# Routing of two mixture-of-experts layers: marks and slot keys in place of index one-hots

### What is the reference?

```python
scores = jax.nn.softmax(flat @ Wr + router_bias, axis=-1)      # 64 experts
topk_scores, topk_idx = jax.lax.top_k(scores, K)               # K = 4
topk_scores = topk_scores / topk_scores.sum(-1, keepdims=True)
eid = topk_idx.reshape(-1); w = topk_scores.reshape(-1); tok = jnp.repeat(jnp.arange(N), K)
oh = jax.nn.one_hot(eid, E, dtype=jnp.int32)
pos = (jnp.cumsum(oh, axis=0) * oh).sum(-1) - 1
valid = pos < CAP                                              # CAP = 64
xb = jnp.zeros((E, CAP, Dx), x.dtype).at[eid, pos].set(flat[tok], mode='drop')
h = jax.nn.silu(jnp.einsum('ecd,edh->ech', xb, Wg)) * jnp.einsum('ecd,edh->ech', xb, Wu)
yb = jnp.einsum('ech,ehd->ecd', h, Wd)
y = yb[eid, jnp.minimum(pos, CAP - 1)] * (w * valid)[:, None]
out = jnp.zeros((N, Dx), x.dtype).at[tok].add(y)               # plus a shared expert
```

### What does the change do?

The index one-hots and the sums over them go. Where they stood, four best logits are overwritten in place by a mark (match-and-replace); the marks are the choices. A slot is made as a key, larger for smaller slots, and the top eight of the keys of a token give its four slots. The one-hots of block and place are 16-bit throughout, with the 32 columns innermost, against two patterns that GpSimd writes once after the scan. The weights are picked in the first eight steps of the experts by comparing keys. The counts move one or more pieces forward among the shared expert's pieces, layer 0's row table from the eighth piece to the fifth, and GpSimd multiplies three early pieces instead of five. Cut to its core, with `best` preset to 1.0, `behind` a 16-bit tile of its own, and the exponentials taken of `best`:

```diff
-EARLY_H = 5, 1
+EARLY_H = 3, 1
...
-CONSTS = 9
-SKIP = float(1 << 20)
+CONSTS = 8
+KEY = {E0: 8192, E1: 16384}
+REPLACED = 2.0
...
-        row_high = sb("row_high", [P, KT])
+        row_high = sb("row_high", [P, KT], BF16)
+        best = sb("best", [P, TILES, 8])
...
+        iota_pk = sb("iota_pk", [P, P, KT], BF16)
+        iota_jk = sb("iota_jk", [P, BLOCKS, KT], BF16)
...
-        part_f = sb("part_f", [P, 2, KT])
-        place_hot = sb("place_hot", [P, KT, P], BF16)
-        block_hot = sb("block_hot", [P, KT, BLOCKS], BF16)
-        block_rows = sb("block_rows", [P, KT, 2, BLOCKS], BF16)
+        part_f = sb("part_f", [P, 2, KT], BF16)
+        place_hot = sb("place_hot", [P, P, KT], BF16)
+        block_hot = sb("block_hot", [P, BLOCKS, KT], BF16)
+        block_rows = sb("block_rows", [P, 2, BLOCKS, KT], BF16)
...
+            def hot_patterns():
+                pool.wait_ge(y_added, 2 * STATE + 2)
+                nc.gpsimd.iota(iota_jk[:], pattern=[[1, BLOCKS], [0, KT]], base=0, channel_multiplier=0,
+                               allow_small_or_imprecise_dtypes=True).then_inc(hot_set, 1)
+                nc.gpsimd.iota(iota_pk[:], pattern=[[1, P], [0, KT]], base=0, channel_multiplier=0,
+                               allow_small_or_imprecise_dtypes=True).then_inc(hot_set, 1)
...
-                        if k == 1:
-                            pool.wait_ge(moe.slots_ready, 2)
...
-                    if (k, w) == ((3, 0) if moe is moe0 else (1, 1)):
+                    if (k, w) == ((1, 1) if moe is moe0 else (1, 0)):
                         count(moe)
-                    if moe is moe0 and (k, w) == (2 * SC - 1, 0):
+                    if moe is moe0 and (k, w) == (4, 0):
...
-                    ins = mm(bank[3][:, 0:2 * n], place_hot[:, c, :], block_rows[:, c, :, 0:n],
+                    ins = mm(bank[3][:, 0:2 * n], place_hot[:, :, c], block_rows[:, :, 0:n, c],
...
-                steps.wait(v.tensor_reduce(tmax[:], lg, AX, ALU.max))
-                steps.wait(v.tensor_tensor(lg, lg, tmax[:].unsqueeze(2).broadcast_to([P, TILES, E]), ALU.subtract))
-                steps.wait(v.tensor_scalar(lg, lg, UNDERFLOW, None, ALU.max))
                 for a in range(TILES):
                     steps.mark(v.max(top_v[:, a, :], lg[:, a, :]))
                 steps.settle()
+                steps.mark(v.tensor_tensor(lg, lg, top_v[:, :, 0:1].broadcast_to([P, TILES, E]), ALU.subtract))
+                steps.mark(v.tensor_tensor(best[:, :, 0:TOPK], top_v[:, :, 0:TOPK],
+                                           top_v[:, :, 0:1].broadcast_to([P, TILES, TOPK]), ALU.subtract))
+                steps.settle()
+                v.tensor_scalar(lg, lg, UNDERFLOW, None, ALU.max).then_inc(moe.key_ready, 1)
+                v.tensor_scalar(best[:, :, 0:TOPK], best[:, :, 0:TOPK], UNDERFLOW, None, ALU.max
+                                ).then_inc(moe.key_ready, 1)
+                dve.wait_ge(moe.key_ready, 2)
                 for a in range(TILES):
-                    ins = v.max_index(top_i[:, a, :], top_v[:, a, :], lg[:, a, :])
-                    steps.mark(ins)
+                    steps.mark(v.match_replace(mk[:, a, :], best[:, a, :], lg[:, a, :], REPLACED))
                 steps.settle()
-                v.tensor_copy(idxf[:], top_i[:, :, 0:TOPK].rearrange("p a k -> p k a")).then_inc(moe.key_ready, 1)
-                dve.wait_ge(moe.key_ready, 1)
+                picks = chosen[:, 0:TILES * E].rearrange("p (a e) -> p a e", e=E)
+                v.tensor_scalar(picks, mk, 1.0, None, ALU.is_gt).then_inc(moe.chosen_ready, 1)
+                dve.wait_ge(moe.chosen_ready, 1)
                 dve.wait_ge(consts_set, CONSTS)
-                steps.wait(v.tensor_tensor(hot.rearrange("p (a e) -> p a e", e=E),
-                                           iota_e[:, 0:E].unsqueeze(1).broadcast_to([P, KT, E]),
-                                           idxf[:].rearrange("p k a -> p (k a)").unsqueeze(2).broadcast_to([P, KT, E]),
-                                           ALU.is_equal))
-                with nc.allow_low_precision(reason="sums of zeros and a one are exact"):
-                    v.tensor_reduce(chosen[:, 0:TILES * E], hot.rearrange("p (k m) -> p m k", k=TOPK), AX,
-                                    ALU.add).then_inc(moe.chosen_ready, 1)
                 dve.wait_ge(moe.cum_done, 1)
-                cm = cum[:].rearrange("p a e -> p (a e)")[:, 0:TILES * E]
+                before = bank[1][:, 0:TILES * E].rearrange("p (a e) -> p a e", e=E)
+                rest = left[:, 0:TILES * E].rearrange("p (a e) -> p a e", e=E)
                 if moe is moe0:
-                    steps.wait(v.tensor_copy(cm, bank[1][:, 0:TILES * E]))
+                    steps.mark(v.scalar_tensor_tensor(mk, before, float(CAP), picks, ALU.is_lt, ALU.mult))
+                    steps.mark(v.tensor_tensor(rest, key_base[:].unsqueeze(1).broadcast_to([P, TILES, E]), before,
+                                               ALU.subtract))
+                    steps.settle()
+                    steps.mark(v.tensor_tensor(ky, rest, mk, ALU.mult))
                 else:
                     steps.wait(v.tensor_copy(counts[:], bank[2][:, 0:E]))
...
                     steps.mark(v.memset(ones_row[:], 1.0))
                     steps.wait(v.tensor_reduce(nblk[:], above[:], AX, ALU.add))
                     steps.wait(v.tensor_tensor_scan(blk_end[:], ones_row[:], nblk[:], 0.0, ALU.mult, ALU.add))
-                    steps.wait(v.tensor_tensor(first_slot[:], blk_end[:], nblk[:], ALU.subtract))
-                    steps.wait(v.tensor_scalar(first_slot[:], first_slot[:], float(BLOCK), None, ALU.mult))
-                    steps.wait(v.tensor_tensor(cm.rearrange("p (a e) -> p a e", e=E),
-                                               bank[1][:, 0:TILES * E].rearrange("p (a e) -> p a e", e=E),
-                                               first_slot[:].unsqueeze(1).broadcast_to([P, TILES, E]), ALU.add))
-                def place(first, last):
-                    r, q = slice(first * TILES, last * TILES), slice(first * TILES * E, last * TILES * E)
-                    steps.wait(v.tensor_tensor(prd[:, q].rearrange("p (k m) -> p k m", k=last - first),
-                                               hot[:, q].rearrange("p (k m) -> p k m", k=last - first),
-                                               cm.unsqueeze(1).broadcast_to([P, last - first, TILES * E]), ALU.mult))
-                    steps.wait(v.tensor_reduce(pos[:, r], prd[:, q].rearrange("p (a e) -> p a e", e=E), AX, ALU.add))
-                    if moe is moe1:
-                        v.tensor_copy(slot_i[:, r], pos[:, r]).then_inc(moe.slots_ready, 1)
-                fidx = idxf[:].rearrange("p k a -> p (k a)")
+                    steps.wait(v.tensor_tensor(first_slot[:], nblk[:], blk_end[:], ALU.subtract))
+                    steps.wait(v.tensor_scalar(first_slot[:], first_slot[:], float(BLOCK), key, ALU.mult, ALU.add))
+                    steps.wait(v.tensor_tensor(rest, first_slot[:].unsqueeze(1).broadcast_to([P, TILES, E]), before,
+                                               ALU.subtract))
+                    steps.mark(v.tensor_tensor(ky, rest, picks, ALU.mult))
+                steps.settle()
+                for a in range(TILES):
+                    steps.mark(v.max(top_k[:, a, :], ky[:, a, :]))
+                steps.settle()
+                v.tensor_scalar(slot_i[:].rearrange("p (k a) -> p k a", k=TOPK),
+                                top_k[:, :, 0:TOPK].rearrange("p a k -> p k a"), -1.0, key, ALU.mult, ALU.add
+                                ).then_inc(moe.slots_ready, 1)
+                dve.wait_ge(moe.slots_ready, 1)
                 fw = wts[:].rearrange("p k a -> p (k a)")
-                if moe is moe0:
-                    place(0, TOPK)
-                    steps.mark(v.tensor_scalar(over[:], pos[:], float(CAP), None, ALU.is_ge))
-                    steps.wait(v.scalar_tensor_tensor(slot[:], fidx, float(CAP), pos[:], ALU.mult, ALU.add))
-                    v.scalar_tensor_tensor(slot_i[:], over[:], SKIP, slot[:], ALU.mult, ALU.add
-                                           ).then_inc(moe.slots_ready, 1)
-                    dve.wait_ge(moe.slots_ready, 1)
-                else:
-                    place(0, 1)
-                    place(1, TOPK)
-                    dve.wait_ge(moe.slots_ready, 2)
...
+                dve.wait_ge(hot_set, 2)
+                steps.mark(v.tensor_tensor(block_hot[:, 0:B, :], iota_jk[:, 0:B, :],
+                                           part_f[:, 0, :].unsqueeze(1).broadcast_to([P, B, KT]), ALU.is_equal))
+                v.tensor_tensor(place_hot[:], iota_pk[:], part_f[:, 1, :].unsqueeze(1).broadcast_to([P, P, KT]),
+                                ALU.is_equal).then_inc(moe.places_ready, 1)
+                steps.settle()
+                v.tensor_tensor(block_rows[:, 0, 0:B, :], block_hot[:, 0:B, :],
```

(87 more changed lines are left out.)

### What does the profiler show before the change?

How to read it: one execution, slowest core, us unless ns; L and a number is a source line. 1 busy time by engine, 2 the same in 40 slices (tenths; PEclk the granted TensorE clock), 3 DMA queues, 4 the chain that set the end, 5 groups by cost and what they waited for, 6 DMA issues and landing times.

```text
span 676.7 us, 10088 instructions
## 1 busy us (share of the span) xinstructions
PE 568.8 (84%) x3128; PEld 452.1 (67%) x3128; DVE 392.1 (58%) x906; ACT 344.6 (51%) x804; POOL 351.1 (52%) x272
## 2 busy tenths in 40 slices
PE   7998999999999999978999977048899189999900
PEld 5965777778777777656458976048448189999900
DVE  4832256877978799996863424198758113333335
ACT  5855698998999899972332322024231032333301
POOL 1000003777768688871467777430188616666633
PEclk9999899999999999978999999558899779999965
DMA  8869900113213113104613982340047469999244
GB/s 306 277 230 330 351 1 1 62 63 98 90 62 121 65 62 125 63 0 149 286 32 98 331 323 76 133 152 1 0 147 229 154 207 313 333 332 327 77 148 163
DMA packets 67418, 106.93 MB, mean 158 GB/s; under 512 B 8464, under 2 KB 55976, under 8 KB 67120
## 3 DMA queue, kind: packets, MB, share of 16 engines
q1 hardware_dynamic: 44848, 75.32, 33.3%
q10 hardware_dynamic: 14848, 15.47, 7.6%
q0 software_dynamic: 7680, 15.62, 7.2%
HBM read 80.16 MB, written 31.59 MB: 165 GB/s over the span
## 4 chain that ended last, share of the span: by engine, by line


## 5 line engine op out<-in xcount | busy, mean ns | idle before, releaser
L584 POOL DMA_INDIRECT results_dram<-yb,row_put x96 | 95.1, 991 | 57.7 <-issue 36.0
L932 PE MATMUL bank<-xbT,ew 128*96 128x128 f32 (+1 forms) x768 | 94.2, 277 | 0.3 <-ACT xbT L1014 0.3
L543 POOL TENSOR_TENSOR y_ssm<-y_ssm,weighted 128x1024 f32<-128x1024 f32 x32 | 75.6, 2365 | 34.9 <-DVE weighted L1366 34.7
L932 PEld LDWEIGHTS bank<-xbT,ew 128*96 128x96 f32 (+1 forms) x768 | 89.2, 175 | 1.0 <-issue 0.9
L1014 ACT ACTIVATE xbT<-bank 128x512 f32<-128x512 f32 x48 | 28.6, 597 | 108.2 <-PE bank L917 81.6
L1360 DVE TENSOR_TENSOR_SCAN bank<-bank,drive 128x512 f32<-128x512 f32 x64 | 78.5, 1227 | 2.1 <-POOL drive L524 0.5
L524 POOL TENSOR_TENSOR drive<-du_sb,b_bc 128x1024 f32<-128x1024 f32 x32 | 75.6, 2364 | 2.9 <-DMA c_bc<-bc_dram 2.9
L1014 ACT ACTIVATE probs<-probs,negmax 128x256 f32<-128x256 f32 x128 | 63.4, 502 | 7.9 <-DVE negmax L1339 7.8
L755 PE MATMUL bank<-vo_w,attT 128*128 128x256 f32 x256 | 62.5, 388 | 1.2 <-ACT attT L1014 0.7
L747 PE MATMUL bank<-ctxT,qT 128*128 128x256 f32 (+1 forms) x256 | 62.1, 386 | 0.0
L803 PE MATMUL bank<-probsT,ctxN_cur 128*128 128x512 f32 x128 | 60.8, 597 | 1.3 <-ACT probsT L1014 1.3
(11 more groups left out here) (173 smaller groups left out, 961.4 us busy)
## 6 DMA issues: line engine op xcount, KB each, us to landing
ew<-in_experts_w SPq DMA_DIRECT2D x16, 768.0 KB
b_bc<-bc_dram SPq DMA_DIRECT2D x16, 512.0 KB, 3.5
c_bc<-bc_dram SPq DMA_DIRECT2D x16, 512.0 KB, 4.8
slots_dram<-zeros SPq DMA_DIRECT2D x4, 2048.0 KB, 17.0
xb<-slots_dram ACTq DMA_DIRECT2D x32, 256.0 KB
ew<-in_experts_gu SPq DMA_DIRECT2D x40, 192.0 KB
fold_w<-in_fold_w SPq DMA_DIRECT2D x8, 640.0 KB, 6.4
ew<-in_experts_gu ACTq DMA_DIRECT2D x24, 192.0 KB
```

The source lines that it names most:

```text
L543: nc.gpsimd.tensor_tensor(y_ssm[:, c, :], y_ssm[:, c, :], weighted[:, c, :], ALU.add).then_inc(y_added, 1)
L584: nc.gpsimd.indirect_dma_start(out=moe.results, out_offset=bass.IndirectOffsetOnAxis(ap=row_put[:, 2 * s + u:2 * s + u + 1], axis=0), in_= ...
L932: ins = mm(bank[2 + parity][0:hidden, (w * 2 + u) * P:(w * 2 + u + 1) * P], ew[:, k, o:o + hidden], xbT[:, parity, c, u * P:(u + 1) * P], ...
```

### What were the times without the change?

| what | us |
|---|---|
| time, median of 3 runs (677.6 to 680.04) | 678.91 |
| the profiled execution's own time | 678.5 |
| its span, first to last instruction | 676.7 |
| TensorE busy / VectorE / ScalarE / GpSimd | 568.8 / 392.1 / 344.6 / 351.1 |
| layer 0: logits ready on VectorE, then the count starts on TensorE after a wait of 1.57 for the choices | 317.27, 329.15 |
| layer 0: rows of slots on TensorE, 32 matmuls | 345.57, 1.09 long |
| layer 0: first token gather on GpSimd; first turned tokens on TensorE | 348.33; 363.83 |
| layer 0: first combination of results on VectorE, after 14.53 idle for the stored results | 438.71 |
| layer 1: logits ready on VectorE, then the count on TensorE | 476.06, 483.59 |
| layer 1: GpSimd's 32 scatters, first start to last end | 489.14 to 538.94 |
| layer 1: TensorE's first tokens after 15.66 idle | 543.32 |

### Did it help?

The edit hardly moved the run time (+0.49%).

The changed kernel takes 681.43 us (median of 16 runs, 676.04 to 684.70), the kernel before 677.79 us beside it (16 runs, 675.45 to 681.06). The ratio is 1.0049, with a 95% interval of 1.0028 to 1.0071: slower by half a per cent, where 672.4 us and a gain had been forecast. The profiled execution of the changed kernel took 676.44 us (span 674.7), one of the three lowest of its 16, so its stages are compared and not its end.

What follows compares the result with a forecast made beforehand. The prediction took layer 1 to be bound by VectorE's routing and GpSimd's 32 scatters, and layer 0 by TensorE's waits, then GpSimd's queue. It summed 678.9 - 5.0 - 1.5 = 672.4 us, 667.5 to 677.0 in 8 of 10 cases.

Steps and rivals of the forecast that it cites:

- The path in layer 1 runs through VectorE's routing and GpSimd's scatters: Layer 1: a microsecond saved ahead of or within the 32 scatters is a microsecond of time; the layer gives 5.0 us.
- In layer 1 the slots come 2.8 us earlier: Layer 1, ahead of the scatters: one-hot, product and sums go, cheaper operations come in; slots about 2.8 us earlier.
- Faster 16-bit operations give 2.2 us back within the scatters: Layer 1's scatters: VectorE operations holding GpSimd's descriptors cost about 5.9 us; halving them returns 3 us, 2.2 taken.
- In layer 0 about 2.5 of the 2.97 us of TensorE's waits go: Layer 0: TensorE's two waits, 1.57 and 1.40 us, are what counts; about 2.5 of their 2.97 us go.
- In layer 0 the rows come some 12 us earlier, which only fills GpSimd's first loads early: Layer 0: rows some 12 us earlier only fill GpSimd's first loads; stores wait for experts' results, these for TensorE's shared expert.
- Picking the weights holds GpSimd's queue 1 us: Layer 0's experts: the weight picking, 32 SBUF operations, holds GpSimd's queue, which sets the pace, about 1 us.
- Layer 0 gives 1.5 us: Layer 0: about 2.5 us of TensorE's waits go, weight picking holds GpSimd's queue about 1 us; gain 1.5 us.
- the strongest way to the other side: Row tables' matmuls reading 32 elements apart, 0.3 us each, add 8.5 us in layer 0: 683.1 us; slower had 0.05.

Runs made afterwards that it cites:

- the first trace: The profiled execution of the changed kernel, nothing altered: 676.44 us, one of the three lowest of its 16 runs, whose median is 681.43 us.
- the second trace: The changed kernel run once more, nothing altered, and traced again: 681.09 us (8 runs), ratio 1.0046 to the kernel before.

### Why was the prediction wrong?

Main cause: the changed kernel pays in layer 0 for what it gains in layer 1. The largest cost is GpSimd's writing of the two constant patterns, 6.4 us of iotas beside VectorE's scaling of the norm, which went from 4.05 to 9.83 us with TensorE waiting for it. With the patterns copied by ScalarE at a moment when it is idle, and nothing else moved, the kernel took 675.15 instead of 681.09 us. The second cost is the row table: its 32 matmuls read elements that lie 32 apart and took 4.06 instead of 1.09 us in layer 0, and TensorE ran at 1.2 GHz for some microseconds behind them, 1.9 to 2.6 us more. With layer 0's one-hots laid out as before and its table one piece later, on top of the first remedy, the kernel took 670.24 us.

Taken against the kernel before beside each, the medians add up step by step. Marks, slot keys and moved pieces alone (one-hots as before, patterns by ScalarE) are 2.6 us below it; the new layout in layer 1 makes that 6.6; the new layout in layer 0 too, 2.6 again; and the patterns on GpSimd, which is the whole change, 3.4 above it.

Point by point:

- *The path in layer 1 runs through VectorE's routing and GpSimd's scatters.* Right. The gain there is 8.3 us in the first trace and 6.9 in the second, where 5.0 were forecast.
- *In layer 1 the slots come 2.8 us earlier.* 2.35 us; match-and-replace costs about what the index search did, 0.16 us a tile.
- *Faster 16-bit operations give 2.2 us back within the scatters.* The mechanism was right, the size too small: the operations halved (4.42 to 2.33 us for the place) and the scatters shrank by 4.5 us. Of these, 3.6 are scatters beside the three one-hot operations, which had cost 5.0 us more than the usual 0.99 each and now cost 1.4 (the prediction had put them and their neighbours at 5.9); 0.9 us came from scatters ahead of them. The Trainium skill, "VectorE: DVE Perf Modes", section "The perf-mode tier table", puts a two-input operation on 2,048 16-bit elements at 1,224 ns; the trace agrees, 1.22 us.
- *Not forecast:* 1.3 us in the first trace alone, because TensorE came out of its wait at a higher clock (16 matmuls in 2.51 us, 3.70 before). The slow table and the shorter wait, 5.18 instead of 15.66 us, do not bring this about by themselves: with both, the second trace of the same kernel has a wait of 5.41 and 3.70 us again.
- *In layer 0 about 2.5 of the 2.97 us of TensorE's waits go.* 1.4 went. The wait for the choices fell from 1.57 to 0.25; that for the row table only from 1.40 to 1.32, because the table was also moved three pieces forward, to where VectorE is again not ready.
- *In layer 0 the rows come some 12 us earlier, which only fills GpSimd's first loads early.* Right in what it does, as GpSimd then idles 7.97 us for TensorE; from the logits to the first load it is 22.4 us instead of 31.1, 8.7 us less.
- *Picking the weights holds GpSimd's queue 1 us.* It held it not at all: from the first turned tokens to GpSimd's last store it is 68.57 us before and 68.49 after.
- *Layer 0 gives 1.5 us.* This is the step that failed. It counted only what the change takes from the routing itself. The two patterns were put at nothing without a reason and cost 5.8 us. The profile before had a sign of it: six scalings take 4.05 us beside GpSimd's last addition, eight take 2.67 in layer 1 with GpSimd idle (rows below). And the stepping reads stood only as the strongest way to the other side, at 8.5 us and outside the sum, in a forecast that gave being slower 0.05; they cost 3.0 us, and the lower clock behind them, which the prediction did not have, another 1.9 to 2.6.

```profile
304.84 2.34 POOL L543 TENSOR_TENSOR y_ssm<-y_ssm,weighted 128x1024 f32<-128x1024 f32 x1 [1.86 <-DVE weighted L1366]
...
469.04 2.67 DVE L1281 TENSOR_SCALAR xn<-xr,moments,rstd 128x256 f32<-128x256 f32 x8
```

On the first of these costs the Trainium skill, "SBUF — State Buffer", section "Who interferes with whom", says that a VectorE operation in its two-port mode, which the scaling's kind can enter, and a GpSimd operation exclude each other for a whole instruction. The trace agrees: with GpSimd's operations from 303.50 to 305.84, 305.91 to 308.06 and 308.02 to 312.28, TensorE gets one scaled tile at 306.04, one at 308.26 and the next ones from 312.48. On the second, the same page (section "Door 1: The DMA port swizzle") says that reading with steps is free for up to eight 16-bit elements; here the step is 32, and a matmul of layer 0's table took 300 instead of 193 ns, one of layer 1's 408 instead of 219. No experiment tried another step.

What stays open: from layer 0's norm to layer 1's second expert step the first trace takes only 1.0 us more than the kernel before, the second 3.1, where the medians differ by 3.4 to 3.6. Of the 2.1 us between the two traces, 1.4 are the first expert step of layer 1, at half clock in the second, and 0.6 lie between the two routings. The stretch ahead of them, which the change does not touch, is 1.3 and 2.0 us shorter in these two traces than in that of the kernel before. Why an execution gets the one or the other was not found. The clock is the candidate: the mean granted clock of the median execution was 0.925 in the changed kernel, 0.929 in the kernel before beside it, and 0.930 with ScalarE's patterns. In the trace with ScalarE's patterns TensorE is at 1.2 GHz from about 481 to 487 us, in layer 1's routing, and logits to slots takes 12.2 instead of 9.9 us. That this happens more often in the changed kernel is argued, not shown. And ScalarE's copies also come later than GpSimd's writing, behind the scalings (from 314.92 us, where GpSimd began at 305.91), so that the experiment does not part the engine from the moment: GpSimd writing the patterns behind the scalings was not tried.

### What carries over to other kernels?

A constant that one engine writes "for free" is not free if another engine works on the path beside it: look in the profile at what runs in that stretch, and give the writing to an engine that holds nobody up while it writes. A layout that doubles the rate of the writer has to be priced at the reader too, and layer by layer: the same one-hots gained 4 us where TensorE was waiting and lost 4 to 5 us where it was the path. And an early result is worth nothing until the wait that ends last moves: price only that.

### What did the runs show that had not been expected?

- A slow stretch of small matmuls can cost twice, though the profile shows TensorE busy all through it. The granted clock was 1.00 up to the 4.06 us table, 0.63 in it and 0.50 for the 3.8 us behind it; with the same table at 1.09 us it stayed at 1.00, and the 24 shared matmuls behind it took 10.55 us.
- A 16-bit operation of 4,096 elements that took 2.3 us took 18.35 us with writes stepping by 128 elements (256 bytes), eight times as long; one of 1,024 elements, with the same steps, took 5.57 us.
- ScalarE's copies of the two patterns, 6,144 elements, took 1.91 and 3.62 us; GpSimd's iotas 2.15 and 4.26. The gain of moving them was not in their length but in whom they hold up.
